# Silu by Tanh in a state-space block, norm arithmetic with PSUM operands, and a reordered start

**Profiler page.** One profiled execution on the slowest core, in us unless ns is written; L12 is line 12 of the kernel. 1 busy time (PEld: TensorE's weight loads), 2 busy tenths in 40 slices (PEclk: granted clock), 3 DMA queues, 4 the chain that ended last, 5 costly groups with the idle time before them and its releaser, 6 DMA issues. The chain is left out here.

```text
span 422.9 us, 6129 instructions; the slowest of 8 cores (417.3 to 422.9 us)
## 1 busy us (share of the span) xinstructions
PE 333.7 (79%) x2020; PEld 253.1 (60%) x2020; DVE 302.0 (71%) x729; ACT 237.3 (56%) x481; POOL 175.7 (42%) x143
## 2 busy tenths in 40 slices
PE   8949778778787865586797679769776987789996
PEld 7827434544463443335797679636444666689995
DVE  3666799869976999977767657564668473767652
ACT  1266975587449745413258645545685665535552
POOL 1036599457835884502346437501100000325554
PEclk9977899888987996888699889955999769989999
DMA  7100102100210020002000000000000000000000
GB/s 171 65 0 0 38 9 67 37 1 0 75 33 7 0 75 0 2 0 94 2 0 2 0 2 0 1 2 0 3 2 0 2 2 2 2 2 1 14 2 12
DMA packets 4305, 7.64 MB, mean 18 GB/s; under 512 B 425, under 2 KB 2089, under 8 KB 4274
## 3 DMA queue, kind: packets, MB, share of 16 engines
q1 hardware_dynamic: 4274, 7.25, 6.2%
HBM read 6.99 MB, written 0.26 MB: 17 GB/s over the span
## 5 line engine op out<-in xcount | busy, mean ns | idle before, releaser
L948 POOL TENSOR_TENSOR hidden_lo<-hidden,hidden_hi 128x512 fp32r<-128x512 f32 x44 | 57.1, 1299 | 139.5 <-ACT hidden_hi L927 139.5
L657 POOL TENSOR_TENSOR drive_then_state<-dtu,b_rows 128x1024 f32<-128x1024 f32 x31 | 73.2, 2367 | 66.3 <-ACT b_rows L620 65.3
L666 DVE TENSOR_TENSOR_SCAN drive_then_state<-bank,drive_then_state 128x256 f32<-128x256 f32 x128 | 82.5, 704 | 13.7 <-ACT bank L630 13.7
L610 PE MATMUL bank<-state_c,ident 128*128 128x512 f32 x128 | 69.1, 663 | 0.0
L630 ACT ACTIVATE bank<-dt,a_neg 128x256 f32<-128x256 f32 x128 | 55.2, 466 | 24.7 <-DVE drive_then_state L666 24.3
L587 PE MATMUL bank<-bc_split,row_select 128*128 128x256 f32 x128 | 42.0, 425 | 27.0 <-DVE state_c L675 22.5
L939 DVE TENSOR_TENSOR silu_gate<-silu_gate,bank 128x512 f32<-128x512 f32 x44 | 30.2, 685 | 33.2 <-ACT silu_gate L922 33.2
L865 PE MATMUL bank<-ffn_xT_hi,ffn_w_hi 128*128 128x256 f32 x176 | 53.5, 304 | 0.0
L587 PEld LDWEIGHTS bank<-bc_split,row_select 128*128 128x128 f32 x128 | 23.7, 214 | 49.4 <-DVE state_c L675 27.7
L927 ACT ACTIVATE hidden_hi<-hidden 128x512 fp32r<-128x512 f32 x44 | 27.8, 631 | 45.0 <-PE bank L884 38.4
L866 PE MATMUL bank<-ffn_xT_hi,ffn_w_lo 128*128 128x256 f32 x176 | 51.9, 295 | 0.0
(11 more groups left out here) (204 smaller groups left out, 642.5 us busy)
## 6 DMA issues: line engine op xcount, KB each, us to landing
ffn_w_raw<-in_wffn SPq DMA_DIRECT2D x11, 384.0 KB, 3.2
w_in<-in_win SPq DMA_DIRECT2D x2, 256.0 KB, 3.8
probs<-in_wqk SPq DMA_DIRECT2D x1, 512.0 KB, 3.2
row_params<-in_rows SPq DMA_DIRECT2D x1, 396.0 KB
stream<-in_x SPq DMA_DIRECT2D x2, 128.0 KB, 3.5
w_out<-in_wout SPq DMA_DIRECT2D x1, 256.0 KB
probs<-in_rel SPq DMA_DIRECT2D x1, 256.0 KB, 3.5
out_x<-stream SPq DMA_DIRECT2D x2, 128.0 KB, 1.8
```

The costliest lines, as they stand in the source:

```text
L610: m = e.matmul(Y[:], ident[:], hc[:, g % 2, i, :], start=(j == 0 and i == 0), stop=(j == PAIRS - 1 and i == 1))
L657: e.tensor_tensor(pair[:, :, :, 1:], over_n, over_h, ALU.mult).then_inc(drive_done, 1)
L666: m = e.tensor_tensor_scan(row[:, 1:], DECAY[i][:, hh * C:(hh + 1) * C], row[:, 1:], start, ALU.mult, ALU.add)
L948: e.tensor_tensor(hl[:, g % 2, :], hf[:, g % 3, :], f32(hh_[:, g % 2, :]), ALU.subtract).then_inc(lo_done, 1)
```

**Starting point.**

| | before |
|---|---|
| median of 3 runs | 427.76 us (422.58 to 431.36) |
| the profiled execution's own time | 424.72 us |
| its span | 422.9 us (the 8 cores: 417.3 to 422.9) |
| PE / DVE / ACT / POOL busy | 333.7 / 302.0 / 237.3 / 175.7 us |
| PE / DVE / ACT busy in 0:40 | 33.20 / 24.26 / 16.31 us |
| PE / DVE / ACT busy in 80:120 | 31.56 / 34.58 / 25.64 us |
| PE / DVE / ACT busy in 350:423 (second FFN) | 61.92 / 42.59 / 35.47 us |

**Task.**

```python
x = x + mamba(_layernorm(x))       # two layers, below
x = x + ffn(_layernorm(x))         # 8 experts, top 2, silu(g) * u
x = x + attention(_layernorm(x))   # 16 heads, causal, ALiBi
x = x + ffn(_layernorm(x))

def _mamba_layer(...):
    xz = jnp.einsum('btd,ed->bte', x, in_w)
    xc, z = jnp.split(xz, 2, axis=-1)
    conv = sum((xpad[:, k:k + Tlen, :] * cw[:, k] for k in range(D_CONV))) + cb
    u = jax.nn.silu(conv)
    x_dbl = jnp.einsum('btd,ed->bte', u, xp_w)
    dt, Bm, Cm = jnp.split(x_dbl, [DT_RANK, DT_RANK + D_STATE], axis=-1)
    dt = jax.nn.softplus(jnp.einsum('btr,dr->btd', dt, dt_w) + dt_b)
    # per step: h = exp(dt * A) * h + dt * u * B;  y = h . C
    y = ys.transpose(1, 0, 2) + u * Dskip
    y = y * jax.nn.silu(z)
    return jnp.einsum('bti,oi->bto', y, out_w)
# each layer: x = _layer_norm(_mamba_layer(x)) + x
```

**Patch.** Silu(v) becomes v(1 + tanh(v/2))/2: ScalarE computes Tanh with a table that also holds Exp, VectorE multiplies half a pair or a pair later, and the factors of one half move into other operations. The convolution's bias becomes a matmul, and its two halves are issued at different places. The norms' steps read one operand from PSUM or from the variance directly, without the separate half variance; the last unit's norm becomes Newton steps and moves into the first FFN's places, with the last gate and output projection. At the beginning TensorE's warm-up matmuls go from 20 to 8, its tap rows come ahead of the first transpose, and VectorE builds the selectors ahead of the taps. The attention weights' low parts move from VectorE to GpSimd, and the D-skip matmuls from pair 0 to pair 4.

```diff
 # places (pairs); units 1 and 2 alike
-        ("m", 1): ((0.5, "pe_out", 0), (1.5, "pe_xT", 2), (1.5, "pe_in", 2), (2, "pe_z", 2), (3.5, "pe_xp", 2),
-                   (3.5, "pe_dt", 2),),
+        ("m", 1): ((0.5, "pe_out", 0), (1.5, "pe_xT", 2), (1.5, "pe_in", 2, 0), (2, "pe_in", 2, 1), (2.5, "pe_z", 2), (4, "pe_xp", 2),
+                   (4, "pe_dt", 2),),
-        ("f", 0): ((2, "pe_fx", 1), (3, "pe_logits", 1), (5, "pe_ct", 1),),
+        ("f", 0): ((0, "pe_out", 3), (2, "pe_fx", 1), (3, "pe_logits", 1), (5, "pe_ct", 1),),
-                   (3.5, "act_silu", 2), (4.25, "act_dtr", 2), (4.5, "act_bc", 2), (5.25, "act_softplus", 2),
+                   (3.25, "act_exp_table"), (3.5, "act_sigmoids", 2), (4.5, "act_ln_table"), (5, "act_bc", 2), (5, "act_dtr", 2), (5.5, "act_softplus", 2),
-        ("m", 1): ((1, "dve_yg", 0), (1.5, "dve_post_moments", 0), (1.75, "dve_post", 0), (5, "dve_bc", 2),
-                   (5.75, "dve_dt", 2),),
+        ("m", 1): ((1, "dve_yg", 0), (1.5, "dve_post_moments", 0), (1.75, "dve_post", 0), (4.5, "dve_u", 2), (4.5, "dve_sz", 2), (5, "dve_bc", 2),
+                   (6, "dve_dt", 2),),
+        ("f", 0): ((-0.5, "dve_yg", 3), (0.5, "dve_post_moments", 3), (0.5, "dve_post", 3), (0.5, "dve_ffn_moments", 1), (0.5, "dve_ffn_finish", 1), (2, "dve_fx", 1),
...
-        def act_silu(e, k):
+        def act_sigmoids(e, k):
             wait(e, yg_done, k - 1)
-            e.preload_act_table_set("silu_and_others")
             s0.ready(e, ("xc", k))
-            for hh in range(H):
-                e.activation(u[:, k % 2, hh, :], s0.bank[:, hh * C:(hh + 1) * C], ACT.Silu, bias=cb[:, layer(k), hh:hh + 1])\
-                    .then_inc(u_done, 1)
+            e.activation(u[:, k % 2].rearrange("p h t -> p (h t)"), s0.bank[:], ACT.Tanh, scale=0.5).then_inc(tanh_done, 1)
             s1.ready(e, ("z", k))
-            e.activation(sz[:, k % 2, :], s1.bank[:], ACT.Silu).then_inc(sz_done, 1)
-            e.preload_act_table_set("natural_log_exp_and_others")
+            e.activation(sz[:, k % 2, :], s1.bank[:], ACT.Tanh, scale=0.5).then_inc(tanh_done, 1)
+
+        def dve_u(e, k):
+            e.wait_ge(tanh_done, 2 * k + 1)
+            both = u[:, k % 2].rearrange("p h t -> p (h t)")
+            e.scalar_tensor_tensor(both, both, 1.0, s0.bank[:], ALU.add, ALU.mult).then_inc(u_done, 1)
+
+        def dve_sz(e, k):
+            e.wait_ge(tanh_done, 2 * k + 2)
+            e.scalar_tensor_tensor(sz[:, k % 2, :], sz[:, k % 2, :], 1.0, s1.bank[:], ALU.add, ALU.mult).then_inc(sz_done, 1)
 # pe_in: one half hh a call
+            m = e.matmul(s0.bank[:, hh * C:(hh + 1) * C], bias_diag[:, layer(k) * H + hh, :], ones[:], start=False, stop=True)
 # LayerNorm.moments
-        e.tensor_scalar(self.half[:], self.mv[:, :, 1], EPS, 0.5, ALU.add, ALU.mult).then_inc(self.done, 1)
 # LayerNorm.finish; y and half are two columns of a PSUM bank (SBUF for some norms), var = self.mv[:, :, 1]
-            e.scalar_tensor_tensor(self.hy[:], self.half[:], -1.0, self.r[:], ALU.mult, ALU.mult).then_inc(self.done, 1)
+            e.scalar_tensor_tensor(self.hy[:], var, EPS, y, ALU.add, ALU.mult).then_inc(self.done, 1)
-            e.tensor_mul(self.h2[:], self.hy[:], self.r[:]).then_inc(self.done, 1)
+            e.scalar_tensor_tensor(self.h2[:], self.hy[:], -0.5, y, ALU.mult, ALU.mult).then_inc(self.done, 1)
 # Newton: per step two operations in a row before, three after
-            e.tensor_mul(self.h2[:], self.hy[:], self.r[:]).then_inc(self.done, 1)
-            for v in (self.r, self.hy) if step < self.NEWTON - 1 else (self.r,):
-                e.scalar_tensor_tensor(v[:], self.h2[:], 1.5, v[:], ALU.subtract, ALU.mult).then_inc(self.done, 1)
+            e.scalar_tensor_tensor(self.hy[:], var, EPS, y, ALU.add, ALU.mult).then_inc(self.done, 1)
+            e.scalar_tensor_tensor(self.h2[:], self.hy[:], 0.5, y, ALU.mult, ALU.mult).then_inc(self.done, 1)
+            e.scalar_tensor_tensor(y if step < self.NEWTON - 1 else self.r[:], self.h2[:], 1.5, y, ALU.subtract, ALU.mult).then_inc(self.done, 1)
...
 # TensorE's beginning
-            pe_idle(e, 20)
+            pe_idle(e, 8)
             e.wait_ge(ld_ident, 16)
-            pe_xT(e, 0)
             e.wait_ge(ld_par, 16)
             pe_tap_rows(e, 0)
+            pe_xT(e, 0)
...
 # VectorE's beginning: selectors ahead of the taps, D-skip diagonals behind them
+            dve_selectors(e)
             e.wait_ge(ld_win, 16)
             dve_taps(e, 0)
+            for n in range(L * H):
+                e.tensor_scalar(bias_diag[:, n, :], ident[:], cb[:, n // H, n % H:n % H + 1], None, ALU.mult).then_inc(bias_diag_done, 1)
             dve_ln_in(e, 1)
+            dve_u(e, 0)
+            dve_sz(e, 0)
```

More of the change, by code:

```diff
@@ L108, with __init__ @@
     GUESS = 0x5F3759DF - 0x00400000 - 0x80000000
-    HALF = 2 * SC + 1
-    def __init__(self, name, sb, sem, calls, applies=True):
-        self.calls, self.applies = calls, applies
+    def __init__(self, name, sb, sem, calls, eps, homes=None, applies=True):
+        self.calls, self.eps, self.applies = calls, eps, applies
         self.st = sb(name + "_bn", [P, SC, 6])
         self.mv = sb(name + "_mean_var", [P, SC, 2])
-        self.half = sb(name + "_half_var", [P, SC])
-        self.hy, self.h2 = sb(name + "_half_var_y", [P, SC]), sb(name + "_half_var_y2", [P, SC])
+        self.hy, self.h2 = sb(name + "_var_y", [P, SC]), sb(name + "_half_var_y2", [P, SC])
         self.r = sb(name + "_rstd", [P, SC])
+        own = sb(name + "_guess", [P, 2 * SC]) if homes is None or None in homes else None
+        self.homes = [own[:] if home is None else home for home in homes or (None,) * len(calls)]
         self.done, self.guessed = sem(name + "_done"), sem(name + "_guessed")
     def steps(self, call):
-        return self.HALF + (3 if self.calls[call] == "act" else 2 + 3 * self.NEWTON)
+        return 2 * SC + (3 if self.calls[call] == "act" else 3 + 3 * self.NEWTON)
     def base(self, call):
@@ L146, in moments @@
         e.wait_ge(self.done, base + 2 * SC)
-        e.tensor_scalar(self.half[:], self.mv[:, :, 1], EPS, 0.5, ALU.add, ALU.mult).then_inc(self.done, 1)
     def act_guess(self, e, call):
-        n = 2 * self.calls[:call].count("act")
-        e.wait_ge(self.done, self.base(call) + self.HALF)
-        e.activation(self.r[:], self.half[:], ACT.Ln, scale=2.0).then_inc(self.guessed, 1)
+        n, guess = 2 * self.calls[:call].count("act"), self.homes[call][:, 0:SC]
+        e.wait_ge(self.done, self.base(call) + 2 * SC)
@@ L154, in act_guess @@
+        e.activation(guess, self.mv[:, :, 1], ACT.Ln, bias=self.eps).then_inc(self.guessed, 1)
         e.wait_ge(self.guessed, n + 1)
-        e.activation(self.r[:], self.r[:], ACT.Exp, scale=-0.5).then_inc(self.guessed, 1)
+        e.activation(guess, guess, ACT.Exp, scale=-0.5).then_inc(self.guessed, 1)
     def finish(self, e, call):
-        n = self.base(call) + self.HALF
+        n = self.base(call) + 2 * SC
+        y, half = self.homes[call][:, 0:SC], self.homes[call][:, SC:2 * SC]
+        var = self.mv[:, :, 1]
@@ L164, in finish @@
             e.wait_ge(self.done, n + 2)
[L165 removed]
+            e.scalar_tensor_tensor(self.r[:], self.h2[:], 1.5, y, ALU.add, ALU.mult).then_inc(self.done, 1)
             return
[L167 removed]
         e.wait_ge(self.done, n)
[L169 removed]
+        e.tensor_scalar(half, var, EPS, 0.5, ALU.add, ALU.mult).then_inc(self.done, 1)
@@ L170, in finish @@
         e.wait_ge(self.done, n + 1)
-        e.tensor_scalar(bits(self.r), bits(self.h2), -1, self.GUESS, ALU.mult, ALU.add).then_inc(self.done, 1)
+        e.tensor_scalar(half.bitcast(I32), half.bitcast(I32), 1, None, ALU.logical_shift_right).then_inc(self.done, 1)
         e.wait_ge(self.done, n + 2)
-        e.tensor_mul(self.hy[:], self.half[:], self.r[:]).then_inc(self.done, 1)
+        e.tensor_scalar(y.bitcast(I32), half.bitcast(I32), -1, self.GUESS, ALU.mult, ALU.add).then_inc(self.done, 1)
@@ L362, in build @@
             aneg = sbm("a_neg", [P, L * H * NS])
-            idle = sbm("idle", [P, C])
-            ln_in = LayerNorm("ln_in", sbm, sem, ("newton",) * CH)
-            ln_out = LayerNorm("ln_out", sbm, sem, ("act",) * UNITS, False)
+            ones = sbm("ones", [P, C])
+            ln_in = LayerNorm("ln_in", sbm, sem, ("newton",) * CH, eps)
+            ln_out = LayerNorm("ln_out", sbm, sem, ("act",) * (UNITS - 1) + ("newton",), eps, (stats_home(7),) * UNITS, False)
         with ExitStack() as region:
@@ L405, in build @@
         xT_done, taps_done, sz_done, u_done = (sem(n) for n in ("xT_done", "w_taps_done", "silu_z_done", "u_done"))
-        tap_rows_done = sem("tap_rows_done")
+        tap_rows_done, tanh_done, bias_diag_done, set_rescale = (sem(n) for n in ("tap_rows_done", "tanh_done", "conv_bias_diag_done", "rescale_set"))
         xp_done, dtr_done, bclo_done, sp_done, dt_done, dtu_done = (sem(n) for n in (
```

(88 more changed lines are left out.)

88 lines of the change are left out of this document (48 added, 40 removed).

**After the run.** Change in run time: -4.3%.

The changed kernel takes 408.87 us (median of 4 runs, 407.26 to 414.23) against 428.34 us (also 4 runs): a ratio of 0.957, with a 95% interval of 0.947 to 0.967. That is 19.5 us less, where 11.8 were forecast. In some executions the cores of one die run longer at a lower granted clock (the clock that TensorE was given, as a share of full speed), and the ratio leaves such executions out. The profiled execution of the changed kernel took 414.23 us; its slowest core, core 3, spans 412.4 us, with a clock of 0.66 from 252 to 337 us, in attention. Over all 48 cores of its six recorded executions the median span is 404.9 us.

A forecast was written before the change was run, and what follows sets the result against it. VectorE was taken to bound the kernel where the change acts, busy 34.58 of 40 us. From 427.8 us, 3 (beginning), 8 (Silu) and 3 (norms) left 413.8, put at 416 for TensorE, with a range of 406 to 424.

The forecast's parts named there:

- the largest term, for Silu: Units 0 to 2: decay and C-row waits removed, 4 us, against 1.3 us of added VectorE products; 8 us in all.
- the term for the norms: Norms on the path: the half variance, 1.90 us beside GpSimd's drive, goes; 1 us for each norm, 3 us in all.
- The beginning: Before the first scan: eight warm-up matmuls end some 5 us earlier; 3 us kept after VectorE's added work.
- The convolution's wait: In the three units: VectorE's 1.65 us wait, removed because the halved convolution lets the C rows through earlier.
- The last unit's norm in the FFN's places: Between VectorE's first two FFN blocks: dearer Newton steps give back what TensorE gains by starting the FFN early; 0.
- the prediction's way to the other side: Slow TensorE clocks and added VectorE products swallow the freed decays; longer Newton chains delay the first FFN; slower 0.04.
- The attention weights: Their move was taken to lie off the path, with an effect of 0.
- TensorE taking some of it back: TensorE, busy 31.56 of 40 us and given the bias matmuls, absorbs some gain: 413.8 becomes 416 us.

**Why the prediction held, and what it had wrong.**

Forecast were 416 us with a range of 406 to 424; measured were 408.87. Direction and range held. Part of that is luck: the largest term, for Silu, was not earned in the way it was argued, and the term for the norms, which was the main cause, was put far too small.

**The main cause: the norms' small steps no longer wait for GpSimd.** With this part alone, on the kernel before, the kernel took 416.36 us against 429.22, a ratio of 0.971: 12.9 of the 19.5 us. In the span of the median core it is 9.3 us of some 15 (420.4 to 411.1, and 404.9 with the whole change). With only the two columns that the steps work on put back into SBUF, the changed kernel took 426.78 us against 408.87; 9 us of that stand in the stretches of an undisturbed core, the rest came with lower clocks. The prediction had the mechanism (a 128x2 operation of 1.90 us where its like take 0.17, with GpSimd's drive, the long operation that builds a pair's input, beside it) and gave it 3 us, 1 us for each norm on the path. This is the mis-sized term.

Two things were missing in it. First, the count: core 0 of the kernel before has ten such steps of the norms, of 0.71 to 2.20 us, 12.8 us in all, in the FFN's and attention's norms too. With the norms' part alone none of these steps is held; three pairs that apply a norm take 1.72 to 2.15 us where such a pair takes 0.6. Second, what hangs on them: VectorE's busy time fell by 8.1 us between these two cores and the span by 13.4 (422.9 to 409.5). In the unit behind the second norm the delay came twice: 2.20 us in the norm, and behind it 2.01 us of VectorE waiting for rows that stood behind a late convolution, which ran at a clock of 0.68 in place of 1.00 after TensorE's pause. There 4.2 us went, of which the held operation was 2.0. In the unit before it only 0.75 us went, as the hold-up moved to the pair that applies the norm.

The Trainium skill, "SBUF — State Buffer", section "Who interferes with whom", says that a VectorE instruction with two SBUF inputs contends with a GpSimd instruction that reads SBUF, that copies and tensor_scalar can in their two-port modes, that the second to issue blocks until the first is done, and that one SBUF input outside those modes doesn't contend. The traces agree: with both inputs in SBUF the step took 1.73 us and ended with GpSimd's drive, with one in PSUM 0.13 us under the same drive.

**The beginning** was forecast at 3 us. The first scan starts 3.76 us earlier. What was missed is what follows: unit 0 ran at a clock of 1.00, where it was 0.85 before. With TensorE's beginning put back (20 warm-up matmuls, the old order, no filler matmuls ahead of unit 0) the kernel took 415.31 us, the first scan started at 28.04 us, and unit 0 took 38.93 us at a clock of 0.91 against 37.46 us.

**Silu in three units** was forecast at 8 us: 4 us of waits gone and 1.3 us of products added in each. Units 0 to 2 did fall by 8.8 us (idle from 19.4 to 8.8 us, busy from 104.0 to 105.9), but not for that reason. With Silu back on ScalarE and its tables around it the same units took 114.0 us, and with the Tanh form but the tables loaded directly beside it 114.4, against 114.6 in the changed kernel, each on a core with the same granted clocks (1.00, 0.91 and 0.91). The failed step is that the wait of 3.42 us for the decays would be earned: over the three units the waits for decays fell from 10.4 to 2.0 us, but 4.1 us of products and 5.1 us of other waits came in their place. Of the 8.8 us, units 1 and 2 give 5.0, and with the norms' part alone they are already as short (77.2 us in both, 82.2 before). Unit 0 gives 3.8, of which the beginning is 1.5; the other 2.3 no run separated.

Yet the kernel with Silu on ScalarE took 417.58 us, 8.7 us more, and the one with the tables beside the Tanh 417.41. In the profiled execution of either, six of eight cores ran units 0 to 2 at lower clocks, in 120.2 to 120.5 us. Over all executions 22 and 16 of their 32 cores had a mean clock below 0.86. Of the changed kernel it was none of 48; beside these two, on the same chip, it was 2 of 32 of the kernel with the attention weights on VectorE and 14 of 56 of the kernel before. So in measured time the new form with its tables apart is worth what the prediction gave it, but by the clock and not by the sum that was forecast. Why the clock falls more often with the other two is open; no run separated it.

**The convolution's wait** of 1.65 us was taken as removed by dividing it. At its place 0.20 us is left, but the next product waits 1.53 us. With Silu on ScalarE and the same division these two are none and 0.18 us, where the first half of the convolution ran at a clock of 1.00 and not 0.66. Dividing it was not tried alone.

**The last unit's norm in the FFN's places** was forecast at 0. From the last gate to VectorE's second FFN block it was 12.13 us on core 0 (13.7 on five of the eight) and is 11.44; with the norms' part alone, at the old places, 11.89. So the longer Newton chain there did not delay the first FFN, as the prediction's way to the other side had feared. What was not forecast is that the unit before it grew from 39.51 to 41.69 us: VectorE's busy time is alike, but its wait for the last sum grew from 2.21 to 3.91 us, and the eight matmuls of that sum took 5.29 us in place of 3.60. On three cores with a clock of 0.91 in that unit, against 0.80, it is 39.6 us; with the norms' part alone it is 38.1. What makes up the rest no run separated.

**The attention weights** moved to GpSimd were called off the path, 0. With them back on VectorE the kernel took 413.63 us, and most of the first FFN 63.68 us against 60.40. VectorE does their 2.03, 0.28 and 1.23 us in a row, ahead of its next block, and TensorE waits 2.17 us for it. But these 3.3 us do not add to the norms' gain: with the norms' part alone and the weights on VectorE, their three operations took 1.76, 0.28 and 0.16 us and that stretch 60.76 us, against 64.70 before. The scaled bias, a 128x4 operation, is the one that had taken 1.23 us.

**TensorE taking some of it back**: the fear was for the added matmuls. On core 0 its clock went the other way, from 0.875 to 0.907 over the span. On core 3, the slowest, it was 0.875.

**What to carry to other kernels.**

Tiny VectorE operations between SBUF tiles in a dependent chain are where GpSimd's long operations hurt: look for rows that last ten times their like and end with GpSimd's, and give them an operand in PSUM. Count all of them, and price them by what hangs on their result, not by their own length: here VectorE's busy time fell by 8.1 us and the span by 13.4. And before moving work off an engine to end a wait, add what the move puts on the engine that waited, and ask which wait ends next: here 8.4 us of waits for decays went, and 9.2 us of products and other waits came. When a kernel's time is that of the slowest of eight cores, compare stretches on cores of like clock before naming a cause: one core's 117.4 us would have spoken for the separate table loads, and its neighbour's 114.4 us spoke against them.

**What the runs showed of the hardware.**

The held operation ends with GpSimd's: the half variance of 1.90 us that starts at 72.02 in the kernel before ends at 73.92 us, and GpSimd's drive there ends at 73.89:

```profile
71.53 2.36 POOL L657 TENSOR_TENSOR drive_then_state<-dtu,b_rows 128x1024 f32<-128x1024 f32 x1
```

A table load costs ScalarE 1.28 us and no more here: in the changed kernel a decay ends at 73.20, the load starts at 73.22, and the next decay starts at 74.51. The Trainium skill, "ScalarE: Activation LUTs", section "What ACT_TABLE_LOAD costs", adds 1.38 us of draining to each, 2.66 us in all. The measured rows decide: with 2.66 us a load set apart could not have fitted before that decay.

The granted clock stood at 1.00 through unit 0 where TensorE was given filler matmuls ahead of it: it was busy 3.42 of the last 4.36 us before the first scan. In the kernel before it was busy 1.23 of 4.12 us there, and the clock was 0.50 in the 7.9 us that followed and 0.85 over the unit; with the beginning put back it was 0.81 of 4.04 us, and the clock 0.57 and 0.91. With the tables beside the Tanh, in slices of 8 us from 32 to 208 us, the clock of core 2 was 0.81 in most and 0.57 to 0.84 in the others; what sets that off no run here shows.
